# Second half of cross-attention in another order, and two expert groups ahead of the weights

## The edit

In cross-attention three engines' programs are reordered: VectorE splits the softmax in two functions, so that the eviction of the last tile's scores comes ahead of tile 0's `result`, and norms each tile right behind its `result`; ScalarE copies one more group of probabilities ahead of the key scores and loads the square-root table later; TensorE splits tile 1's `context`, and changes the order of `out`, `context` and `transposes`. In the expert stage the first two `hidden` groups of tile t + 1 are issued ahead of tile t's `weights`.

```diff
--- before.py
+++ after.py
@@ -1048,6 +1048,9 @@
                                                    ps_s[:, g, 0:G * S2].rearrange("p (h s) -> p h s", s=S2),
                                                    bias[:, 0:1, :].to_broadcast([P, G, S2]), ALU.add)
                 last.then_inc(sc_used, 1)
+
+            def less_maximum(i):
+                u = i % 2
                 dve.wait_ge(sc_used, i + 1)
                 nc.vector.tensor_reduce(pm[:, u, :], sc[:, u, :, :], AX_X, ALU.max).then_inc(sm_max, 1)
                 dve.wait_ge(sm_max, i + 1)
@@ -1095,37 +1098,43 @@
             query_affine(2)
             query_norm(3)
             softmax(0)
+            less_maximum(0)
             query_affine(3)
             softmax(1)
+            less_maximum(1)
             softmax(2)
+            less_maximum(2)
             context(0)
             copy_cT(0)
+            softmax(3)
             result(0)
             norm_result(0)
-            softmax(3)
+            less_maximum(3)
+
             context(1)
-
             dve.wait_ge(sim_copied, 2)
             nc.vector.memset(carrier[:, :], 0.0)
             then(best_keys(nc, top, sim))
             copy_cT(1)
-            positions_of_best(nc, top, topi, sim, range(8))
+            positions_of_best(nc, top, topi, sim, range(2))
+            positions_of_best(nc, top, topi, sim, range(2, 6))
             result(1)
+            norm_result(1)
+            positions_of_best(nc, top, topi, sim, range(6, 12))
             context(2)
-            positions_of_best(nc, top, topi, sim, range(8, 12))
-            norm_result(1)
+            positions_of_best(nc, top, topi, sim, range(12, 14))
             copy_cT(2)
-            then(positions_of_best(nc, top, topi, sim, range(12, GS)))
+            then(positions_of_best(nc, top, topi, sim, range(14, GS)))
+            result(2)
+            norm_result(2)
             then(next_keys(nc, top, sim))
-            result(2)
             context(3)
             then(positions_of_next(nc, top, topi, sim))
             copy_cT(3)
-            norm_result(2)
             then(pair_sums(nc, top, cand))
             result(3)
+            norm_result(3)
             then(best_sums(nc, cand, val))
-            norm_result(3)
 
         @block.scalar
         def _(act):
@@ -1218,14 +1227,15 @@
             nc.scalar.activation(spare[:, 2:3], w["eps2"][:, 0:1], ACT.Sqrt)
             deviation(0, r_var, r_sd)
             nc.scalar.activation(spare[:, 0:1], w["eps2"][:, 0:1], ACT.Exp)
+            copy_pT(2, range(2))
             weigh(0)
-            copy_pT(2, range(2))
             exp(3)
-            nc.scalar.activation(spare[:, 3:4], w["eps2"][:, 0:1], ACT.Sqrt)
+            copy_pT(2, range(2, 3))
             for hf in range(2):
                 act.wait_ge(sim_ready, hf + 1)
                 nc.scalar.copy(sim[:, hf * FH:(hf + 1) * FH, :].rearrange("p g k -> p (g k)"), ps_s[:, hf, :]).then_inc(sim_copied, 1)
-            copy_pT(2, range(2, NG))
+            copy_pT(2, range(3, NG))
+            nc.scalar.activation(spare[:, 3:4], w["eps2"][:, 0:1], ACT.Sqrt)
             copy_pT(3, range(1))
             deviation(1, r_var, r_sd)
             copy_pT(3, range(1, NG))
@@ -1344,15 +1354,17 @@
                         mm = nc.tensor.transpose(ps_t[0:S2, g % 2, h * P:(h + 1) * P], sc[:, u, g * G + h, :], ident[:, :])
                     mm.then_inc(pT_ready, 1)
 
-            def context(i):
+            def context(i, groups):
                 u = i % 2
-                pe.wait_ge(pT_copied, (i + 1) * NG)
-                if 1 <= i < QTILES - 1:
+                if 1 <= i < QTILES - 1 and 0 in groups:
 
                     pe.wait_ge(cx_ready, i)
-                for h in range(H):
+                for h in range(groups[0] * G, (groups[-1] + 1) * G):
+                    if h % G == 0:
+                        pe.wait_ge(pT_copied, i * NG + h // G + 1)
                     mm = nc.tensor.matmul(ctx_bank(i)[:, h * HV:(h + 1) * HV], pT[0:S2, u, h, :], v_sb[0:S2, h, :], start=True, stop=True)
-                mm.then_inc(av_ready, 1)
+                if NG - 1 in groups:
+                    mm.then_inc(av_ready, 1)
 
             def out_t(i):
                 u = i % 2
@@ -1423,26 +1435,28 @@
             scores(2)
 
             pe.wait_ge(km_copied, KM_CHUNKS)
-            context(0)
+            context(0, range(NG))
             transposes(1, range(NG))
             out_t(0)
             scores(3)
             out(0)
-            context(1)
+            context(1, range(2))
+            transposes(2, range(2))
             norm_transposes(0)
-            transposes(2, range(2))
+            context(1, range(2, NG))
             key_scores()
+            out_t(1)
             transposes(2, range(2, NG))
-            out_t(1)
-            context(2)
             out(1)
-            transposes(3, range(NG))
+            context(2, range(NG))
+            transposes(3, range(2))
             norm_transposes(1)
             out_t(2)
-            context(3)
+            transposes(3, range(2, NG))
             out(2)
+            context(3, range(NG))
+            norm_transposes(2)
             out_t(3)
-            norm_transposes(2)
             out(3)
             norm_transposes(3)
 
@@ -1525,6 +1539,7 @@
         NH, NW = NC // 4, P // 16
         BEFORE_NUMBERS, EARLY, BY_COPY = 6, 7, 4
         BEFORE_PICKS = 8
+        AHEAD = 2
         WPARTS = 3
         TH, AW = 4, 2
 
@@ -1616,7 +1631,8 @@
             key_scores(1)
             for t in range(QTILES):
                 for g in range(NH):
-                    hidden(t, g)
+                    if t == 0 or g >= AHEAD:
+                        hidden(t, g)
                     if g == picks_after(t):
                         if t > 0:
                             result(t - 1, range(BEFORE_PICKS))
@@ -1625,6 +1641,9 @@
                     key_scores(t + 2)
                 if t > 0:
                     result(t - 1, range(BEFORE_PICKS, NC))
+                if t + 1 < QTILES:
+                    for g in range(AHEAD):
+                        hidden(t + 1, g)
                 weights(t)
             result(QTILES - 1)
 
```

## What the kernel has to compute

```python
# cross-attention, 16 heads of 16
q = _ln(x @ Wq.T + bq, qn_w, qn_b) * scale
k = _ln(k, kn_w, kn_b)
p = softmax(where(padding_mask, q @ k.T, -inf))
x = x + (p @ v) @ Wo.T + bo
# experts: 8 heads, 64 keys on each of two sides, 16 of the 4096 pairs
q = (rms_norm(layernorm(x)) @ wq).reshape(B, T, 8, 2, 128)
sim = einsum('bthpd,hkpd->pbthk', q, keys)
s1, i1 = top_k(sim[0], 16); s2, i2 = top_k(sim[1], 16)
final_scores, pk = top_k(s1[..., :, None] + s2[..., None, :], 16)
hidden = gelu(einsum('btd,bthkd->bthk', x_norm, expert_down[final_idx]))
out = einsum('bthk,bthkd->btd', hidden * relu(final_scores), expert_up[final_idx])
```

## The kernel as it stood

| | |
|---|---|
| time, median of 3 runs | 584.7 us (583.62 to 586.49) |
| profiled execution: its time / span of its slowest core | 585.0 us / 583.2 us |
| spans of the 8 cores | 578.3 to 583.2 us |
| busy share: TensorE, VectorE, ScalarE, GpSimd | 90%, 83%, 63%, 26% |

### One profiled run, no edit

One profiled execution on the slowest core, in us unless ns is written; L12 is line 12 of the kernel. 1 busy time (PEld: TensorE's weight loads), 2 busy tenths in 40 slices (PEclk: granted clock), 3 DMA queues, 4 the chain that ended last, 5 costly groups with the idle time before them and its releaser, 6 DMA issues. The chain is left out here.

```text
span 583.2 us, 11873 instructions; the slowest of 8 cores (578.3 to 583.2 us)
## 1 busy us (share of the span) xinstructions
PE 523.4 (90%) x4318; PEld 443.0 (76%) x4318; DVE 481.5 (83%) x1599; ACT 368.2 (63%) x686; POOL 153.6 (26%) x172
## 2 busy tenths in 40 slices
PE   2999999999999999999978999589399999789978
PEld 1467888888888788878757878358398889679966
DVE  4768888898889988897766847689999999999860
ACT  2448788878888788878624473034973972873840
POOL 3042333333333333334042000010161061071040
PEclk9999999999999999999987987569789999979979
DMA  7332121111111112137259200000000000000000
GB/s 165 115 85 56 40 44 41 40 39 32 38 37 37 39 41 42 33 73 227 86 166 343 109 1 2 0 1 2 2 3 1 2 13 2 1 12 1 2 12 9
DMA packets 19766, 29.05 MB, mean 50 GB/s; under 512 B 6396, under 2 KB 14332, under 8 KB 19324
## 3 DMA queue, kind: packets, MB, share of 16 engines
q1 hardware_dynamic: 19708, 28.30, 18.6%
HBM read 18.72 MB, written 1.05 MB: 34 GB/s over the span
## 5 line engine op out<-in xcount | busy, mean ns | idle before, releaser
L298 PE MATMUL b_ps_s<-g_trig_r,b_uv 128*128 128x512 f32 x384 | 112.2, 400 | 0.6 <-DVE g_room L607 0.6
L534 DVE CUSTOM_DVE_ANT_0 b_sx<-b_ps_s,b_odd 128x512 f32<-128x512 f32 x128 | 83.2, 688 | 28.1 <-ACT b_odd L427 26.5
L444 ACT CAST b_pT<-b_ps_t 128x512 fp32r<-128x512 f32 x128 | 68.9, 591 | 30.9 <-PE b_ps_t L309 30.8
L571 DVE TENSOR_TENSOR b_pT<-b_ps_t,b_pT 128x512 fp32r<-128x512 f32 x128 | 81.8, 681 | 1.7 <-ACT b_pT L444 1.7
L435 ACT ACTIVATE b_probs<-b_sx,b_nmax 128x1024 f32<-128x1024 f32 x64 | 74.1, 1158 | 11.5 <-DVE b_nmax L538 11.3
L298 PEld LDWEIGHTS b_ps_s<-g_trig_r,b_uv 128*128 128x128 f32 x384 | 67.6, 189 | 12.0 <-DVE g_room L607 1.0
L324 PE MATMUL b_ps_o<-b_pT,g_vr 128*128 128x512 f32 x256 | 69.5, 395 | 1.2 <-DVE b_pT L571 0.7
L309 PE MATMUL b_ps_t<-g_ident,b_probs 128*128 128x128 f32 x512 | 66.6, 273 | 3.3 <-ACT b_probs L435 3.2
L309 PEld LDWEIGHTS b_ps_t<-g_ident,b_probs 128*128 128x128 f32 x512 | 59.2, 141 | 13.5 <-ACT b_probs L435 6.0
L1838 POOL TENSOR_TENSOR g_bench<-g_room,g_bench 128x512 f32<-128x512 f32 x28 | 39.4, 1450 | 106.6 <-ACT g_bench L1683 106.4
L1563 PE MATMUL f_ps_h<-g_xrT,g_dn 128*128 128x128 f32 x512 | 58.8, 276 | 2.2 <-ACT g_room L1675 2.2
(11 more groups left out here) (234 smaller groups left out, 893.7 us busy)
## 6 DMA issues: line engine op xcount, KB each, us to landing
g_ks<-g_room SPq DMA_DIRECT2D x64, 64.0 KB, 2.4
g_dn<-in_f_dnT_dram SPq DMA_DIRECT2D x1, 4096.0 KB, 18.9
g_up<-in_f_up_dram SPq DMA_DIRECT2D x1, 4096.0 KB, 30.8
g_qv<-g_km SPq DMA_DIRECT2D x64, 32.0 KB
g_bench<-in_f_wqT_dram SPq DMA_DIRECT2D x1, 2048.0 KB, 11.4
a_x<-in_x_dram SPq DMA_DIRECT2D x4, 256.0 KB, 5.4
g_qu<-g_xrT SPq DMA_DIRECT2D x32, 32.0 KB, 2.0
g_qu<-g_x SPq DMA_DIRECT2D x32, 32.0 KB, 2.0
```

The costliest lines, as they stand in the source:

```text
L298: nc.tensor.matmul(ps_s[:, s % 2, w, :], uv[:, u, pu, w, q], trig_r[:, pt, w, :], start=(n == 0), stop=False)
L444: nc.scalar.copy(pT[:, h % 2, 0, 4 * g:4 * g + 4, i * P:(i + 1) * P], ps_t[:, g, :].rearrange("p (j n) -> p j n", j=4)).then_inc(hi_done, 1)
L534: nc.vector.tensor_tensor_reduce(out=sx[:, s % 2, n * PAIRS:(n + 1) * PAIRS], in0=ps_s[:, s % 2, 0, :], in1=odd[:, s % 2, :], scale=1.0, s ...
L571: nc.vector.tensor_tensor(pT[:, h % 2, 1, at[0], at[1]], ps_t[:, g, :].rearrange("p (j n) -> p j n", j=4), pT[:, h % 2, 0, at[0], at[1]].b ...
```

## Timing with the edit

Change in run time: +2.5%.

The changed kernel takes 600.97 us (median of 10 runs) against 585.91 us for the kernel before: ratio 1.0254, 95% interval 1.0234 to 1.0274, some 15 us slower. Some executions of these kernels, of the one before too, took 5 to 9% longer, with one die at a lower granted clock; the ratios here leave them out. The profiled execution took 601.0 us; its cores span 591.3 to 599.3 us, and their mean granted clock is 0.923 to 0.936 (before 0.938 to 0.950).

The account below looks back on a forecast made before the run. VectorE was taken to carry cross-attention's second half, its idle stretches being waits for TensorE. 584.7 + 4 (cross-attention) + 0.5 (experts) = 589.2, less a little for closed gaps: 588.7 us, range 583.5 to 592.5.

Parts of the forecast that it names:

- Slower, by some 4 us: Whole kernel: forecast 588.7 us, from 584.7 us plus the added terms; chance of being slower 0.62.
- Both terms of the sum: Whole kernel: 4 us added by cross-attention and 0.5 us by the expert stage, on top of 584.7 us.
- The key scores come about 2 us later: Cross-attention, tile 0: ScalarE copies tile 2's probability group 2 before the score copies, so VectorE gets scores about 2 us later.
- VectorE waits 4 to 5 us for tile 1's deviation: Cross-attention: deviation behind projection and context products (2.05 plus 4.51 us); VectorE waits 4 to 5 us, replacing about 2.5 us idle.
- TensorE idles until VectorE has copied the context: Cross-attention: tile 1's output projection, ahead of tile 2's context products, waits for VectorE's copy after its first maxima; no size given.
- The cross-attention block ends about 4 us later: End of cross-attention: later scores (2 us) and the deviation wait together delay the block's end by about 4 us.
- The groups moved ahead had run in the shadow of GpSimd's products, and 0.5 to 1 us of moving them reaches the end: Expert stage: tile 1's weights pushed about 3 us, tile 2's 4.63 us wait absorbs most; 0.5 to 1 us remains.
- The rival: denser work lifts the granted clock: Cross-attention: TensorE's 4.51 and 2.05 us products shrink, half of VectorE's idle time goes, time 580 us; faster 0.13.

## Review

### Why the change cost 15 us where 4 were forecast

The main cause: the change moved TensorE's work out of places where it bridged a wait, so that TensorE fell idle for 3.4 to 3.9 us ahead of work whose results the other engines wait for; that work then came late, and ran for longer at 1.2 instead of 2.4 GHz. In the expert stage that clock is the loss: the two groups ahead alone cost 1.42% (1.00 to 1.85%), and with the gap behind the weights filled by products that go nowhere the kernel is within 0.4% of the one before. In cross-attention, where the kernel before already ran in part at 1.2 GHz, place and clock share it: the new order of cross-attention without the moved groups costs 1.67% (1.37 to 1.98%), with tile 1's output projection put back behind tile 2's context products 0.68%, and with the gap ahead of that projection only filled by unused products 0.88%. Of the 9.8 us that the stage loses on the slowest core, putting that projection back recovers 6.7 us; filling the gap recovers about 3 of these, and 4 on a core where the clock stayed up, which is the clock's share. The other 3.1 us go with the clock of tile 3's context products: with the projection put back, on two cores where these took 3.97 and 3.84 instead of 6.85 us, the stage took 52.6 and 52.8 us, against 52.65 on the slowest core before. This last part is read from cores that differ within one run, and not from an edit. The two halves of the change cost 1.67 and 1.42% alone, 3.09% together, which is more than the 2.54% of the whole; why they do not quite add up is not shown.

Point by point:

- **Slower, by some 4 us: right way, wrong size.** Forecast 588.7 us with a range to 592.5; measured 600.97 us. Both terms of the sum were too small: 4 us for cross-attention, where 9.8 were measured, and 0.5 us for the experts, where 5.9 were measured in the full change.
- **The key scores come about 2 us later.** VectorE's wait for them rose by 3.0 us, from 3.58 to 6.59. The copy of probabilities that ScalarE now makes ahead of the score copies is 1.65 us of it, measured by putting the score copies first again. The rest is key scores that themselves end later (352.0 us on TensorE against 349.7, on the slowest cores); the prediction had them "no earlier", not later.
- **VectorE waits 4 to 5 us for tile 1's deviation.** The chain is the one named (projection, context products, transposes, copy, deviation); the wait was 7.29 us. The term that was mis-sized is the context products: taken at 4.51 us from the trace of before, where they ran at a mean clock of 0.81, and measured at 6.85 us at 0.50, since they now follow a gap: 2.3 us of the some 2.8 that were missing. That gap had been forecast too ("TensorE idles until VectorE has copied the context"), but not what it does to the products behind it.
- **The cross-attention block ends about 4 us later.** It ends 9.8 us later. Besides the two waits above, tile 3's context products, moved behind tile 2's projection, take 6.84 us instead of 4.88 and bring a wait of 2.5 us that was not on the list; VectorE's waits for the projections became shorter, from 8.6 to 3.7 us.
- **The groups moved ahead had run in the shadow of GpSimd's products, and 0.5 to 1 us of moving them reaches the end.** This step failed: 5.9 us in the full change, and some 7 us with the groups moved alone. They had run in that shadow, as said, and the wait of 4.63 us ahead of tile 2's weights did absorb them, but in the shadow they had kept TensorE busy. Without them a gap of 3.4 to 3.9 us opens in each of three tiles, the six groups behind it take 12.6 to 13.9 us instead of 11.0, and the transposed picks (the numbers of the chosen experts), which VectorE needs next, come later: on the slowest core its wait for them rose from 1.8 to 6.2 us, and to 8.6 us with the groups moved alone. The prediction counted what the moved groups push back, and put the gap that they leave at nothing.
- **The rival: denser work lifts the granted clock.** The clock was the right thing to watch, and it went the other way: 0.923 to 0.936 a core instead of 0.938 to 0.950.

The Trainium skill, TensorE: Matmul & The Clock Gate, Part 1, says that "the default state is throttled, and activity releases the throttle", and, under HAM oscillation, tells of a kernel whose work starts cold behind each wait for a transfer. The expert stage agrees: with the groups moved alone the granted clock is 0.50 for the 5.4 us behind the gap, and with the gap filled it is 1.00 throughout the groups on core 7. Cross-attention does not fit that sentence, and there the measurement decides: TensorE worked without a break from 357.0 to 365.5 us, and the clock stayed at 0.50.

What stays open: what sets the clock of tile 3's context products, which differed between cores of one run; and the other moves of the diff in cross-attention, none of which was tried alone. Two simple remedies for the wait of 7.29 us were not tried either. Tile 1's deviation had its input at 360.26 us, while ScalarE stood idle for 10.44 us up to 366.74 us for the copy ahead of it; the deviation could go ahead of that copy, or VectorE's norm back behind its searches.

### What to carry to other kernels

Work that waits for nothing and runs in the shadow of another engine's wait is not free to move: look what TensorE does in that stretch once it is gone, and at which granted clock the work behind it then runs. A duration read from a trace holds for the clock that it was granted there, so a term for work that will follow a new gap is to be taken from rows at the lower level. On an engine that takes its program in order, every wait that is moved up holds all that stands behind it: VectorE's norm of tile 1, moved up right behind its sum, kept the searches behind it waiting for 7.29 us here.

### What the runs showed of the hardware

A gap costs according to what follows it. In the kernel before, the weights of tile 2 (bf16 products of 32 columns) follow an idle wait of 4.63 us and take 8.07 us, with the granted clock at 0.50 from 512.5 to 518 us; those of tile 1 follow one of 0.57 us and take 7.83 us at 1.00. The hidden groups of tile 3 (fp32, 128 columns) take 13.85 us in the changed kernel, behind a wait of 3.92 us and at 0.50 from 538.4 to 544 us, and 10.98 us in the kernel before, behind 1.00 us and at 1.00. The lower clock costs 0.24 us in the one place and 2.87 us in the other: the change moved the gap from the cheap place to the dear one.

With the gap filled in the expert stage, cores 2 and 3 showed a granted clock that is neither of the two levels, to the end of the execution; core 3, one stretch of it:

```profile
540.00:557.00 17.00, 17.00 (x173) 14.97 (x171) 14.73 (x14) 14.84 (x39) 0.00 (x0) 0.81 0.00 1
```
